# TensorE does the second shared step ahead of the last two output projections, with the last quarter's carried products inside it

## The chip, the cores and the metric
The kernel runs on all 8 cores of one Trainium2 chip. Each core takes one sequence of 512 tokens by 256 channels, with the same weights, and no core talks to another. The metric is the device time of the slowest core in microseconds (us).

## The reference, cut to what matters
A Mamba-2 mixer and a mixture-of-experts layer stand one behind the other, each between a layer norm of its input and one of its output, with a residual.

```python
# mixer, per head h and chunk of tokens:  state S runs from chunk to chunk
y = (C @ B.T * decay) @ (x * dt) + decay_from_start * (C @ S) + x * D
y = rmsnorm(y * silu(z)) * norm_w
x1 = x + layernorm(y @ W_out)
# feed-forward on h = layernorm(x1)
shared = (silu(h @ sh_gate) * (h @ sh_up)) @ sh_down           # 704 wide
routed = sum over 16 experts of comb[e] * ((silu(h @ w_gate[e]) * (h @ w_up[e])) @ w_down[e])
out = x1 + layernorm(routed + sigmoid(h @ sh_gate_w) * shared)
```

comb holds the softmax weights of the best four experts of a token, scaled to a sum of one, and zero elsewhere.

## The kernel before, in words
The 512 tokens are worked in four quarters of 128 tokens (q = 0 to 3). The reference's chunk length does not show; the scan uses quarters as its chunks. For each quarter TensorE (PE) makes the products inside the quarter (`scan_inside`, L1244) and adds what comes from earlier quarters (`scan_carried`, L1229: two matmuls of `state` with `ce`). VectorE (DVE) then adds the skip path (L816) and multiplies by the gate (L825, it writes `yg`). PE multiplies `yg` by the output weights (`project_out`, L1284, four matmuls for a quarter), and DVE takes statistics of it (L832), forms the variance term `ve` (L844), GpSimd (POOL) raises it to the power -0.5 (L421, it writes `rs`), DVE makes the residual (L854, two quarters together), and a second layer norm follows (L864 to L882 on DVE, L427 on POOL, L576 on ScalarE, ACT). `turn_x2(1)` (L1301) turns its result for the third and fourth quarter, ACT copies the high part (L580) and DVE subtracts to get the low part (L886). The sum of squares for the norm of the mixer goes by POOL (L412, L417) and PE (`sum_squares`, L1290) to DVE (L848).

The feed-forward works in steps. A step s is one chunk of 128 hidden units: steps 0 to 5 are the six shared chunks for the first 256 tokens, steps 6 to 11 the same for the last 256 tokens, and then come 22 routed chunks for all 512 tokens. Each factor is split into a high and a low part, so that each product is three matmuls (L1088 to L1090, and L1395 to L1397 for the down product). A step on PE is a gate product (six matmuls), an up product (six matmuls), and two steps later its down product. Between them ACT applies silu (L611, L613), DVE multiplies gate and up (`hidden`, L1002), ACT copies the high part of the result (L623) and DVE makes the low part (`hidden_low`, L1015, it writes `seg_lo`). The weights of a chunk are split by ACT (L562) and POOL (L405). The gate and up products alternate between two pairs of PSUM banks, so step s waits for `hidden` and `hidden_low` of step s - 2.

Every engine executes its own list in the written order; semaphores are the only links. PE's list around the change is: step 0, then the function `rest_of_scan` (through the table `after_up`), then step 1, and so on. The tables `after_up` and `amid_up` name what PE does behind a step's products and between its gate and up products. DVE's list there is:

```python
hidden(0); hidden_low(0)
skip_path(3); gate(3)
out_stats(1)      # waits for both last projections and the sums of squares
hidden(1)
residual(1)
hidden_low(1)
residual_stats(1)
hidden(2)
```

ACT's list there is silu of step 0, squares of quarter 2, `hidden_high(0)`, squares of quarter 3, silu of step 1. The router of the last tokens hangs on `turn_x2(1)`: logits, best four (DVE, L933 to L973), the turned weights `comb_t`, a store to DRAM and broadcast loads back (SyncE, SP, L328 and L336), with loads of expert weights (L318) between them on the same queue.

Of the kernel before, what the change touches and what calls it, by code (L numbers as in the profile page):

```python
# [16 lines left out]
QS = SEQ // P  # L17
# [23 lines left out]
EARLY = SHARED_CHUNKS  # L41
# [3 lines left out]
FIRST_ROUTED = 2 * SHARED_CHUNKS  # L45
# [61 lines left out]
def sandwich_kernel(nc, x, w_in, w_out, small_d, gates_w, moe_w, ident_d, causal_d, later_d, index_d, out):  # L107
# [6 lines left out]
    def sem(name):  # L114
        if name not in sems:
            sems[name] = whole.enter_context(nc.semaphore(name))
        return sems[name]
# [34 lines left out]
    with whole:  # L152
# [119 lines left out]
        def out_cols(q):  # L272
            return p_out[q][:, 0:D_MODEL]
# [24 lines left out]
        with nc.Block() as block:  # L298
# [786 lines left out]
            def _(pe):  # L1085
# [139 lines left out]
                def carried(q, g):  # L1225

                    c = q % 2
                    pair = p_y[c][:].rearrange("p (j g l) -> p g j l", j=2, g=2)[:, g]
                    return nc.tensor.matmul(pair, state[:, g, :], ce[c][:, g], start=False, stop=True, skip_group_check=True)  # L1229
# [21 lines left out]
                def scan_carried(q):  # L1251

                    pe.wait_ge(sem("ce_done"), q)
                    pe.wait_ge(sem("state_done"), q)
                    carried(q, 0)
                    carried(q, 1).then_inc(sem("y_filled"), 1)
# [13 lines left out]
                def project_out(q):  # L1270
                    pe.wait_ge(sem("yg_done"), q + 1)

                    if q == 0:
                        pe.wait_ge(sem("w_o_done"), 1)
                        pe.wait_ge(sem("z_done"), HEADS)
                    elif q == 1:
                        pe.wait_ge(sem("mix_done"), 2)
                        pe.wait_ge(sem("bw_done"), 2)
                    elif q == 2:
                        pe.wait_ge(sem("x1_done"), 1)  # L1280
                    elif q == 3:
                        pe.wait_ge(sem("yg_done"), QS)
                    for h in range(HEADS):
                        last = nc.tensor.matmul(p_v[q], yg[q % 2][:, h, :], w_o[:, h, :], start=(h == 0), stop=(h == HEADS - 1), skip_group_check=True)  # L1284
                    last.then_inc(sem("projected"), 1)

                def sum_squares(q):

                    pe.wait_ge(sem("sq_sum_done"), q + 1)
                    nc.tensor.matmul(p_sq[q // PAIR][:, q % PAIR:q % PAIR + 1], sq_sum[q % 2][:], ones[:], start=True, stop=True, skip_group_check=True).then_inc(sem("sq_filled"), 1)  # L1290
# [136 lines left out]
                def mark(i):  # L1427

                    if i == 0:
                        pe.wait_ge(sem("centred_done"), 1)  # L1430
                    else:
                        pe.wait_ge(sem("spread_made"), 1)
                    nc.tensor.matmul(out_cols(i * PAIR + 1), rows_r[0][:], xt_hi[:, 0, 0:D_MODEL], start=True, stop=True).then_inc(sem("bank_marked"), 1)

                def rest_of_scan():
                    scan_carried(QS - 1)
                    for q in range(PAIR, QS):
                        project_out(q)
                    for q in range(PAIR, QS):
                        sum_squares(q)  # L1440

                after_up = {0: rest_of_scan, EARLY + 2: lambda: mark(0), EARLY + 5: spread_first, FIRST_ROUTED: lambda: mark(1)}
                amid_up = {EARLY: turn_logits, EARLY + 4: turn_comb}

                def down_all(s):
                    half = STEPS[s][1]
# [70 lines left out]
```

## Time and profile before

| what | value |
|---|---|
| three timed runs | 180.58, 180.8, 181.5 us; median 180.8 us |
| span of the profiled execution, slowest core | 179.0 us |
| spans of the eight cores | 178.3 to 179.0 us |
| busy: PE, DVE, ACT, POOL | 167.3, 109.1, 90.7, 85.4 us |
| PE matmuls | 1009 |

The span runs from the first to the last instruction of a core. The profiled execution has no device time of its own beside the three timed runs; the median of those lies 1.8 us above its span, and that is taken as what lies around the span. "Idle before" in a row is the time for which the engine stood still ahead of that instruction, and the arrow names what ended it. Each fp32 matmul of the mixer's end is two records in the trace.

### The profile page before, as it was taken

The page shows a single profiled execution, that of the slowest core. Times are in us where ns is not written, and L with a number is a line of the kernel's source. Part 1 is how long each engine was busy: PE and PEld are TensorE (multiplying, and loading weights), DVE is VectorE, ACT ScalarE, POOL GpSimd, SP SyncE. Part 2 cuts the span into 40 slices and gives each one's busy share as a digit, 9 for nine tenths or more (in the row PEclk, how much of TensorE's full clock was granted, in tenths as well). Part 3 has the DMA queues.
Part 4 walks back from the last instruction along what each step waited for, and adds up shares of the span by engine and source line. Part 5 has one row for each costly group of instructions (what it writes and reads, how often), then busy time and mean ns, then how long its engine had stood idle before and what let it go on. Part 6 is the DMA issues. An engine that isn't in the chain of part 4 may idle for free.

```text
span 179.0 us, 2864 instructions; the slowest of 8 cores (178.3 to 179.0 us)
## 1 busy us (share of the span) xinstructions
PE 167.3 (93%) x1009; PEld 144.6 (81%) x1009; DVE 109.1 (61%) x247; ACT 90.7 (51%) x161; POOL 85.4 (48%) x80
## 2 busy tenths in 40 slices
PE   5999999996889999999999999999999999999960
PEld 4677767894879989978888888888888888888850
DVE  1459988977758459655457764444455545544473
ACT  3484999833824543582265464444444444443321
POOL 7385699866568400164345644444444444440011
PEclk9999999999999999999999999999999999999996
DMA  5881800003422410025858899577668799430003
GB/s 121 190 240 18 244 6 0 2 0 88 115 39 88 114 65 0 2 47 106 234 185 212 177 190 149 153 226 204 154 148 164 136 139 105 132 66 4 0 0 117
DMA packets 11215, 19.61 MB, mean 110 GB/s; under 512 B 1840, under 2 KB 4784, under 8 KB 11200
## 3 DMA queue, kind: packets, MB, share of 16 engines
q1 hardware_dynamic: 10768, 19.27, 47.4%
q10 hardware_dynamic: 432, 0.15, 0.4%
q8 instruction: 8, 0.13, 0.3%
q14 instruction: 7, 0.06, 0.1%
HBM read 18.86 MB, written 0.56 MB: 108 GB/s over the span
## 4 chain that ended last, share of the span: by engine, by line
PE 59%; DVE 11%; DMA 9%; ACT 6%; issue 6%; SPq 3%; POOL 2%; DVEq 1%; POOLq 1%; ACTq 0%
PE bank L1088 12%; PE bank L1090 12%; PE bank L1089 12%; PE bank L1395 6%; PE bank L1396 5%; PE bank L1397 5%; DMA win_raw<-in_W_in 5%; DMA win_raw<-in_moe 3%; PE bank L1284 3%; DVE bank L1002 2%; SPq L336 2%; DVE conv L730 1%; ACT conv L496 1%; DVE seg_lo L1015 1%; PE bank L1244 1%
## 5 line engine op out<-in xcount | busy, mean ns | idle before, releaser
L405 POOL TENSOR_TENSOR w_lo<-win_raw,w_hi 128x768 fp32r<-128x768 f32 x15 | 27.7, 1849 | 35.2 <-ACT w_hi L562 34.6
L623 ACT ACTIVATE seg_hi<-bank 128x512 fp32r<-128x512 f32 (+2 forms) x34 | 17.8, 523 | 43.6 <-DVE bank L1002 43.6
L405 POOL TENSOR_TENSOR win_lo<-win_raw,win_hi 128x768 fp32r<-128x768 f32 (+1 forms) x13 | 23.5, 1806 | 24.5 <-ACT win_hi L562 23.9
L1015 DVE TENSOR_TENSOR seg_lo<-bank,seg_hi 128x512 fp32r<-128x512 f32 (+1 forms) x32 | 19.4, 607 | 16.8 <-ACT seg_hi L623 16.5
L999 DVE TENSOR_TENSOR weighted<-bank,spread 128x512 f32<-128x512 f32 x22 | 15.2, 692 | 23.3 <-ACT bank L613 23.1
L1088 PE MATMUL bank<-xt_hi,win_hi 128*128 128x512 f32 (+1 forms) x76 | 28.2, 371 | 0.3
L1090 PE MATMUL bank<-xt_hi,win_lo 128*128 128x512 f32 (+1 forms) x76 | 27.7, 364 | 0.0
L1089 PE MATMUL bank<-xt_lo,win_hi 128*128 128x512 f32 (+1 forms) x76 | 27.7, 364 | 0.0
L1088 PE MATMUL bank<-xt_hi,w_hi 128*128 128x512 f32 (+1 forms) x70 | 25.4, 362 | 0.0
L1090 PE MATMUL bank<-xt_hi,w_lo 128*128 128x512 f32 (+1 forms) x70 | 25.1, 359 | 0.0
L1089 PE MATMUL bank<-xt_lo,w_hi 128*128 128x512 f32 (+1 forms) x70 | 25.1, 359 | 0.0
L1002 DVE TENSOR_TENSOR bank<-weighted,bank 128x512 f32<-128x512 f32 (+2 forms) x34 | 20.4, 601 | 5.9 <-ACT weighted L611 2.8
L613 ACT ACTIVATE bank<-bank 128x512 f32<-128x512 f32 x22 | 12.8, 584 | 11.8 <-PE bank L1090 11.8
L1395 PE MATMUL bank<-w_hi,seg_hi 128*128 128x256 f32 x60 | 17.0, 283 | 0.0
L1088 PEld LDWEIGHTS bank<-xt_hi,win_hi 128*128 128x128 f32 x76 | 14.3, 188 | 3.3 <-ACT b_tok L547 0.5
L1397 PE MATMUL bank<-w_hi,seg_lo 128*128 128x256 f32 x60 | 16.9, 282 | 0.0
L1396 PE MATMUL bank<-w_lo,seg_hi 128*128 128x256 f32 x60 | 16.9, 281 | 0.0
L1090 PEld LDWEIGHTS bank<-xt_hi,win_lo 128*128 128x128 f32 x76 | 14.3, 188 | 2.5
L1089 PEld LDWEIGHTS bank<-xt_lo,win_hi 128*128 128x128 f32 x76 | 14.3, 188 | 1.8
L1090 PEld LDWEIGHTS bank<-xt_hi,w_lo 128*128 128x128 f32 x70 | 13.2, 188 | 2.1
L1088 PEld LDWEIGHTS bank<-xt_hi,w_hi 128*128 128x128 f32 x70 | 13.2, 188 | 1.7
L1089 PEld LDWEIGHTS bank<-xt_lo,w_hi 128*128 128x128 f32 x70 | 13.2, 189 | 1.6
(207 smaller groups left out, 348.2 us busy)
## 6 DMA issues: line engine op xcount, KB each, us to landing
win_raw<-in_moe SPq DMA_DIRECT2D x27, 384.0 KB, 4.6
spread<-comb_scratch SPq DMA_DIRECT2D x7, 256.0 KB, 6.7
spread<-comb_scratch SPq DMA_DIRECT2D x4, 224.0 KB, 5.3
spread<-comb_scratch SPq DMA_DIRECT2D x4, 192.0 KB, 6.6
spread<-comb_scratch SPq DMA_DIRECT2D x4, 160.0 KB, 4.7
x_in<-in_x SPq DMA_DIRECT2D x2, 256.0 KB, 4.3
win_raw<-in_W_in SPq DMA_DIRECT2D x2, 256.0 KB, 7.5
win_raw<-in_W_in SPq DMA_DIRECT2D x1, 512.0 KB, 9.1
```

The source lines that it names most:

```text
L405: nc.gpsimd.tensor_tensor(w_lo[slot_of(c)][:, w_cols(c)], raw[c % RAW_SLOTS][:, w_cols(c)], f32(w_hi[slot_of(c)][:, w_cols(c)]), ALU.subtr ...
L613: nc.scalar.activation(p_g[b][:], p_g[b][:], ACT.Silu).then_inc(sem("silu_g_done"), 1)
L623: nc.scalar.activation(h_hi[s % H_SLOTS][rows, cols], hidden_bank(s)[rows, cols], ACT.Copy).then_inc(sem("h_hi_done"), 1)
L999: nc.vector.tensor_tensor(weighted[b][:], p_g[b][:], spread[r % SPREAD_SLOTS][:], ALU.mult).then_inc(sem("weighted_done"), 1)
L1002: nc.vector.tensor_tensor(hidden_bank(s)[rows, cols], weighted[b][rows, cols], hidden_bank(s)[rows, cols], ALU.mult).then_inc(sem("hidden_ ...
L1015: nc.vector.tensor_tensor(dst, hidden_bank(s)[rows, cols], f32(h_hi[s % H_SLOTS][rows, cols]), ALU.subtract).then_inc(sem("h_lo_done"), 1)
L1088: nc.tensor.matmul(dst, lh, rh, start=start, stop=False)
L1089: nc.tensor.matmul(dst, lh, rl, start=False, stop=False)
L1090: return nc.tensor.matmul(dst, ll, rh, start=False, stop=stop)
L1395: nc.tensor.matmul(dst, hh[:, tokens(q)], hi, start=(s == (0, EARLY)[q // PAIR] and q % PAIR == 0), stop=False, skip_group_check=True)
L1396: nc.tensor.matmul(dst, hh[:, tokens(q)], lo, start=False, stop=False, skip_group_check=True)
L1397: last = nc.tensor.matmul(dst, hl[:, tokens(q)], hi, start=False, stop=(s in (EARLY - 1, FIRST_ROUTED - 1, len(STEPS) - 1)), skip_group_ch ...
```

## The change
The carried products of the last quarter leave `rest_of_scan` and go between the gate and the up product of step 1. What is left of `rest_of_scan`, the projections of quarters 2 and 3 and their sums of squares, goes from behind step 0 to behind step 1. No instruction is added or removed; the lists of DVE, ACT, POOL and SP stay as they are.

```diff
                 def rest_of_scan():
-                    scan_carried(QS - 1)
                     for q in range(PAIR, QS):
                         project_out(q)
                     for q in range(PAIR, QS):
                         sum_squares(q)
...
-                after_up = {0: rest_of_scan, EARLY + 2: lambda: mark(0), EARLY + 5: spread_first, FIRST_ROUTED: lambda: mark(1)}
-                amid_up = {EARLY: turn_logits, EARLY + 4: turn_comb}
+                after_up = {1: rest_of_scan, EARLY + 2: lambda: mark(0), EARLY + 5: spread_first, FIRST_ROUTED: lambda: mark(1)}
+                amid_up = {1: lambda: scan_carried(QS - 1), EARLY: turn_logits, EARLY + 4: turn_comb}
```

On PE, behind step 0 (whose last rows are bank1 and bank7), the gate product of step 1 (bank4) now stands ahead of the two carried matmuls, and the up product (bank3) behind them:

```order
 L1347 MATMUL bank7<-xt_lo,w_hi0 128x256 x2
+L1088 MATMUL bank4<-xt_hi,w_hi1 128x256 [waits mix_done,x2_lo_done,w_lo_done]
+L1089 MATMUL bank4<-xt_lo,w_hi1 128x256
+L1090 MATMUL bank4<-xt_hi,w_lo1 128x256
+L1088 MATMUL bank4<-xt_hi,w_hi1 128x256
+L1089 MATMUL bank4<-xt_lo,w_hi1 128x256
+L1090 MATMUL bank4<-xt_hi,w_lo1 128x256
 L1229 MATMUL bank2<-ce1,state 128x2x128 [waits state_done,ce_done]
 L1229 MATMUL bank2<-ce1,state 128x2x128
+L1088 MATMUL bank3<-xt_hi,w_hi1 128x256 [waits carry_done]
```

The six gate matmuls moved up past the carried matmuls, the projections and the sums of squares.

On PE, behind the last sum of squares (bank5), the twelve rows of step 1 are gone, and step 2 (bank1) follows at once:

```order
 L1290 MATMUL bank5<-ones,sq_sum0 128x1 [waits sq_sum_done]
 L1290 MATMUL bank5<-ones,sq_sum1 128x1 [waits sq_sum_done]
-L1088 MATMUL bank4<-xt_hi,w_hi1 128x256 [waits mix_done,x2_lo_done,w_lo_done]
-L1089 MATMUL bank4<-xt_lo,w_hi1 128x256
-L1090 MATMUL bank4<-xt_hi,w_lo1 128x256
-L1088 MATMUL bank4<-xt_hi,w_hi1 128x256
-L1089 MATMUL bank4<-xt_lo,w_hi1 128x256
-L1090 MATMUL bank4<-xt_hi,w_lo1 128x256
-L1088 MATMUL bank3<-xt_hi,w_hi1 128x256 [waits carry_done]
```

Everything behind that place keeps its order.

## Rows read from the trace of the kernel before

**Rows 1.** One routed stretch: us, busy PE, PEld, DVE, ACT, POOL, granted clock, DMA.
```profile
120.00:150.00 30.00, 30.00 (x172) 26.18 (x171) 14.75 (x22) 13.62 (x22) 13.11 (x8) 1.00 0.78 152
```

**Rows 2.** PE in order of time: end of step 0 to step 2 (start, duration).
```profile
46.76 0.40 PE L1347 MATMUL bank<-xt_lo,w_hi 128*128 128x256 f32 x2
47.65 1.13 PE L1229 MATMUL bank<-ce,state 128*128 128x256 f32 x4 [0.49 <-DVE ce L798]
48.62 1.89 PE L1284 MATMUL bank<-w_o,yg 128*128 128x256 f32 x8
51.13 1.96 PE L1284 MATMUL bank<-w_o,yg 128*128 128x256 f32 x8 [0.62 <-DVE yg L825]
52.94 0.50 PE L1290 MATMUL bank<-ones,sq_sum 128*128 128x1 f32 x4
53.30 0.37 PE L1088 MATMUL bank<-xt_hi,w_hi 128*128 128x256 f32 x1
...
54.09 0.28 PE L1088 MATMUL bank<-xt_hi,w_hi 128*128 128x256 f32 x1
...
54.80 0.28 PE L1088 MATMUL bank<-xt_hi,w_hi 128*128 128x256 f32 x1
```

**Rows 3.** DVE in order of time, from the last skip path to `hidden_low(1)`.
```profile
49.57 0.69 DVE L816 TENSOR_TENSOR bank<-bank,xd 128x512 f32<-128x512 f32 x1
...
54.12 0.68 DVE L844 SCALAR_TENSOR_TENSOR ve<-sse,mv 128x2 f32<-128x2 f32 x1
55.07 0.43 DVE L1002 TENSOR_TENSOR bank<-weighted,bank 128x256 f32<-128x256 f32 x1 [0.28 <-PE bank L1090]
55.61 0.88 DVE L854 SCALAR_TENSOR_TENSOR x<-bank,rs,x_in 128x256 f32<-128x256 f32 x2
56.41 0.42 DVE L1015 TENSOR_TENSOR seg_lo<-bank,seg_hi 128x256 fp32r<-128x256 f32 x1
```

**Rows 4.** POOL in order of time: chunks 1 and 2, then chunk 3 and the power.
```profile
43.30 3.61 POOL L405 TENSOR_TENSOR w_lo<-win_raw,w_hi 128x768 fp32r<-128x768 f32 x2 [0.60 <-DVE xn L882]
...
52.95 1.83 POOL L405 TENSOR_TENSOR win_lo<-win_raw,win_hi 128x768 fp32r<-128x768 f32 x1
54.87 0.70 POOL L421 TENSOR_TENSOR rs<-ve,power 128x2 f32<-128x2 f32 x1
```

**Rows 5.** DVE: the same variance term of the first two quarters.
```profile
38.15 0.16 DVE L844 SCALAR_TENSOR_TENSOR ve<-sse,mv 128x2 f32<-128x2 f32 x1
```

**Rows 6.** PE: up product of step 3, `turn_x2(1)`, down product of step 4.
```profile
57.66 0.28 PE L1088 MATMUL bank<-xt_hi,win_hi 128*128 128x256 f32 x1
...
60.97 0.60 PE L1301 MATMUL bank<-ident,xn 128*128 128x128 f32 x4
...
64.25 0.38 PE L1395 MATMUL bank<-win_hi,seg_hi 128*128 128x256 f32 x1
64.48 0.28 PE L1396 MATMUL bank<-win_lo,seg_hi 128*128 128x256 f32 x1
```

**Rows 7.** ACT in order of time, from step 3's silu to the turned rows.
```profile
59.16 0.60 ACT L576 ACTIVATE xn<-x,shift,rs 128x256 f32<-128x256 f32 x1 [0.93 <-DVE shift L879]
59.67 0.36 ACT L611 ACTIVATE weighted<-bank 128x256 f32<-128x256 f32 x1
60.53 0.39 ACT L623 ACTIVATE seg_hi<-bank 128x256 fp32r<-128x256 f32 x1 [0.49 <-DVE bank L1002]
61.16 0.38 ACT L629 ACTIVATE logit_rows<-bank 36x256 f32<-36x256 f32 x1 [0.25 <-PE bank L1123]
61.60 0.60 ACT L580 ACTIVATE xt_hi<-bank 128x512 fp32r<-128x512 f32 x1
```

**Rows 8.** The chain of work that ended last, 76 to 90 us, in order of time.
```profile
76.39 1.58 DMA comb_scratch<-comb_t
...
81.02 5.79 DMA win_raw<-in_moe
...
89.76 0.47 PE bank L1088
```

## The prediction
> **What bounds the kernel now.** I read the page first, for which engine fills the span, then the busy times by stretch, then PE's list in order of time around the edit, and last DVE, POOL and ACT around each place where PE waits or is waited for. In the routed half PE is busy for all of 30.00 us of a stretch of 30.00 us at a granted clock of 1.00 [rows 1]; there only fewer PE instructions, or an earlier start, can shorten the time. The edit takes no instruction away, so all that it can bring is an earlier start. Between step 0 and step 2 PE has two holes. Step 0's last two matmuls start at 46.76, matmuls of 256 columns follow each other by 0.12 (six take 0.71, from 54.09 to 54.80), so PE is free at 47.00 and stands until the carried products at 47.65. The third quarter's projection starts at 48.62; the fourth's eight records run from 51.13 to the sums of squares at 52.94, 1.81 for a quarter, so PE is free at 48.62 + 1.81 = 50.43 and stands until 51.13 [rows 2]. The holes are 0.65 and 0.70, together 1.35 us. Step 1's twelve matmuls, which follow from 53.30 to 54.80, take 1.50, and have work to fill both.
>
> **PE after the edit, up to step 2.** The gate product of step 1 starts at 47.00 if its inputs are there: POOL ended the low parts of chunks 1 and 2 at 43.30 + 3.61 = 46.91 [rows 4], and it needs chunk 1, the earlier of the two. Six matmuls make 47.71. The carried products could start at 47.65, so they don't wait; they took 48.62 - 47.65 = 0.97 and end at 48.68. The up product takes 0.79 rather than 0.71, since the first fp32r matmul behind fp32 ones costs 0.08 more (six from 53.30 to 54.09 are 0.79), and ends at 49.47. The third projection ends at 51.28. The fourth may start from 51.13 and so doesn't wait; it ends at 53.09, the sums of squares (0.36) at 53.45. Step 2 starts at 53.45 in place of 54.80: **1.35 us earlier** [rows 2].
>
> **What the edit makes late.** The carried products end 0.06 later. DVE's skip path waits for them, but started only at 49.57 [rows 3], nearly a microsecond behind their end at 48.62; it hides that. The projections and sums end 0.15 later (53.09 against 52.94, and 53.45 against 53.30), and for them DVE does wait: statistics, then the variance term, then POOL's power, the residual, the second norm, `turn_x2(1)`. Does the 0.15 travel down that chain? The variance term started at 54.12 and took 0.68, where the same instruction of the first half took 0.16 [rows 3, 5]. It ended at 54.80, and POOL's split of chunk 3 ended at 52.95 + 1.83 = 54.78 [rows 4]: it seems held for as long as POOL worked. POOL's start doesn't hang on this edit, since that split stands ahead of the power and behind squares of the same `yg`. Issued at 54.27, the variance term should still end at 54.80, so up to 0.68 - 0.16 = 0.52 us of lateness is free. I take 0 for it; the other end is 0.15.
> By the Trainium skill (SBUF — State Buffer, "Practical consequences"), a DVE instruction with two SBUF inputs contends with a GpSimd instruction that reads SBUF, and the second one is blocked until the first is done. The two forms here fit that rule, and the trace agrees with 0.68 against 0.16. With the rule the lateness costs nothing; if the 0.68 had another cause, it would cost 0.15.
>
> **Where the 1.35 is given back.** First place: step 3's up product, which overwrites the bank that `hidden_low(1)` reads. Step 2's matmuls take 0.08 + 1.42 = 1.50 and end at 54.95, step 0's down product (six, 0.71) at 55.66, step 3's gate product at 56.37. `hidden_low(1)` stands on DVE behind `residual(1)`, which waits for POOL's power from 54.87 to 55.57; it started at 56.41 and ended at 56.83 [rows 3, 4]. None of that moves: `hidden(1)`, which waited 0.28 for PE at 55.07, will start about 54.82, but the residual keeps its 55.61. So PE stands from 56.37 to 56.87 and goes on there instead of at 57.66 [rows 6]: 0.79 of the 1.35 is left. A restart costs 0.11 (after the wait at 64.25 the second matmul came after 0.23 and not 0.12 [rows 6]), which leaves 0.68. `turn_x2(1)` then starts at 60.97 - 0.68 = 60.29; its input was ready at 59.16 + 0.60 = 59.76 [rows 7].
>
> Second place: ACT's copy of the turned rows (L580). Ahead of it stand step 3's high part, which started at 60.53 and hangs on that same unmoved DVE chain, and the copy of the logits. ACT's next instruction starts 0.09 before the listed end of the one before (59.16 + 0.60 against 59.67), so the logits' copy starts at 60.53 + 0.30 = 60.83 and the turned rows' copy at 60.83 + 0.29 = 61.12, in place of 61.60 [rows 7]. **0.48 us is left.** With whole durations it would be 61.30 and a gain of 0.30; if ACT did not hold it at all, PE's 0.68.
>
> From there the low part of the turned rows, the products of step 4, its low part and PE's wait at 64.25 [rows 6] hang on that copy and move with it. Behind them come logits, router, `comb_t`, its store at 76.39, the broadcast loads and the weight load behind them on the same queue (81.02, 5.79 us) and PE at 89.76 [rows 8]. Each link of this chain is released by the one before, the loads too, so the shift passes through. Then PE is full [rows 1], and carries it to the end.
>
> **The sum.** Against the profiled execution: 179.0 + 0 (instructions) - 1.35 (holes) + 0.56 (wait for `hidden_low(1)`) + 0.11 (restart) + 0.20 (ACT) = 178.5 us. The runs' median lies 1.8 above that execution's span, and that part has nothing of the edit: 180.8 - 0.5 = **180.3 us**. 0.5% of this kernel is 0.9 us, about what a measurement can tell from no change; so this forecast is a small gain that counts as the same. Its own range is 0.15 (ACT with whole durations, 0.30, and the late projections not hidden, 0.15) to 0.68, that is 180.1 to 180.7. Chance 0.60.
>
> **Rivals.**
> (a) The whole 1.35 arrives: 179.45. It needs `hidden_low(1)` and ACT's copy not to hold PE. Against it: `hidden_low(1)` waits in DVE's list behind the residual, and nothing of POOL's power moves. For it: PE fills the end, and a shorter hole by way of `hidden(1)` could let the DVE chain run a little sooner than I see. Chance 0.12.
> (b) The gain is used up before it arrives: 180.8. Two ways: the chain by DRAM behind `comb_t` ends when a load lands, and this load took 5.79 us [rows 8] for reasons of traffic that an earlier start need not improve; or the power of the last quarters is late by 0.5. Chance 0.18.
> (c) Slower: the late projections. If PE couldn't fill the holes, the whole 1.50 of step 1 would stand ahead of them. The variance term would issue at 55.62, past POOL's split, end at 55.78 and not 54.80, and be 0.98 late. That lateness reaches step 3's high part on ACT (61.51) and the turned rows' copy (62.10 against 61.60): +0.5, **181.3 us**. It decides from the point where the lateness, less the free 0.52, exceeds the 0.48 gained, so from a lateness of 1.0 us. I work out 0.15, since the rows show the inputs of the gate product and of the carried products in time. Chance 0.10, and half of it for a result over 0.5%.
>
> **How the numbers follow.** Faster by over 0.5% (below 179.9) is (a) with a little of my own case's far end: 0.13. Slower by over 0.5% (above 181.7) is half of (c) and a little for what I don't see: 0.06. Within 0.5%: 0.81. The range takes in (a) at 179.45, my case, and (b) with 0.3 above it for the scatter of runs (one of the three of before lay 0.2 below the median, one 0.7 above it): 179.4 to 181.1. It leaves (c) out.
>
> **What would show it.** In the changed profile: PE's idle ahead of L1229 and of the second L1284 group gone; step 2 at about 53.45; the variance term (L844) longer by its lateness in reverse, about 0.53, and ending at 54.80; L421 still at 54.87 and L1015 at 56.41; a new idle of 0.5 on PE ahead of L1088, released by DVE `seg_lo` L1015; ACT's L580 at about 61.1, with no idle ahead; `comb_t` stored at about 75.9; PE at 89.3 into the third routed step. I am wrong if L421 starts later than 54.9, if the new PE wait is longer than 0.6, or if L580 moves but the store of `comb_t` doesn't.

## The result and the profile after

The changed kernel ran in 180.49 us (median of 8) beside 181.0 us for the kernel before (median of 8, in the same sessions). The ratio is 0.9963, 95% interval 0.9946 to 0.998: 0.7 us faster, between 0.4 and 1.0 us, and inside the 0.5% within which the forecast put it. The forecast was a gain of 0.5 us. Two of the eight executions of the changed kernel (183.89 and 196.27 us) and the profiled one of `lo3_before` were in the chip's slower state, in which some cores show a lower granted clock (0.82 at 196.27 us); every ratio and interval is of fast executions alone.

The profiled execution spans 178.8 us on its slowest core (177.9 to 178.8 over the cores; before, 178.3 to 179.0). Its slowest core is another one, and that core began step 0 later: the last two matmuls of step 0 start at 47.10 there and at 46.76 in [rows 2]. So 0.34 is taken from a time of these rows before it is held against a row of before.

PE from the end of step 0 to step 2 in the changed kernel, in order of time (start, duration, engine, line), as in [rows 2]:

```profile
47.10 0.40 PE L1347 MATMUL bank<-xt_lo,w_hi 128*128 128x256 f32 x2
47.34 0.28 PE L1088 MATMUL bank<-xt_hi,w_hi 128*128 128x256 f32 x1
...
48.05 1.07 PE L1229 MATMUL bank<-ce,state 128*128 128x256 f32 x4
48.77 0.47 PE L1088 MATMUL bank<-xt_hi,w_hi 128*128 128x256 f32 x1
49.08 0.28 PE L1089 MATMUL bank<-xt_lo,w_hi 128*128 128x256 f32 x1
...
49.69 3.75 PE L1284 MATMUL bank<-w_o,yg 128*128 128x256 f32 x16
53.28 0.50 PE L1290 MATMUL bank<-ones,sq_sum 128*128 128x1 f32 x4
53.64 0.37 PE L1088 MATMUL bank<-xt_hi,w_hi 128*128 128x256 f32 x1
...
57.21 0.39 PE L1088 MATMUL bank<-xt_hi,win_hi 128*128 128x256 f32 x1 [0.47 <-DVE seg_lo L1015]
...
60.63 0.60 PE L1301 MATMUL bank<-ident,xn 128*128 128x128 f32 x4
...
64.05 0.38 PE L1395 MATMUL bank<-win_hi,seg_hi 128*128 128x256 f32 x1 [0.22 <-DVE seg_lo L1015]
```

No row from 47.34 to 53.64 lists an idle time, and the two projections are one run of 16 records. But the fourth projection still starts when its input is there. In a view of PE that begins at 51.58 its eight records stand alone, and DVE's row above them is the instruction that made its input:

```profile
50.64 0.69 DVE L825 TENSOR_TENSOR yg<-bank,gate_z 128x512 f32<-128x512 f32 x1
...
51.48 1.97 PE L1284 MATMUL bank<-w_o,yg 128*128 128x256 f32 x8
```

51.48 - 0.34 = 51.14, and it was 51.13 in [rows 2]. The third projection begins at 49.69 and, by the spacing of its records, would leave PE free at 51.42, so 0.06 of the second hole is left. Step 2 starts at 53.64 - 0.34 = 53.30, 1.50 us earlier than in [rows 2]. Then comes a wait that the kernel before did not have: 0.47 in its row, ahead of step 3's up product, until `hidden_low(1)` (L1015).

DVE, POOL and ACT of the changed kernel around the same places, to be held against [rows 3, 4, 7]:

```profile
54.46 0.67 DVE L844 SCALAR_TENSOR_TENSOR ve<-sse,mv 128x2 f32<-128x2 f32 x1
55.05 0.42 DVE L1002 TENSOR_TENSOR bank<-weighted,bank 128x256 f32<-128x256 f32 x1
55.95 0.88 DVE L854 SCALAR_TENSOR_TENSOR x<-bank,rs,x_in 128x256 f32<-128x256 f32 x2 [0.47 <-POOL rs L421]
56.74 0.41 DVE L1015 TENSOR_TENSOR seg_lo<-bank,seg_hi 128x256 fp32r<-128x256 f32 x1
```

```profile
53.29 1.82 POOL L405 TENSOR_TENSOR win_lo<-win_raw,win_hi 128x768 fp32r<-128x768 f32 x1
55.21 0.70 POOL L421 TENSOR_TENSOR rs<-ve,power 128x2 f32<-128x2 f32 x1
```

```profile
60.86 0.38 ACT L623 ACTIVATE seg_hi<-bank 128x256 fp32r<-128x256 f32 x1 [0.50 <-DVE bank L1002]
61.15 0.36 ACT L629 ACTIVATE logit_rows<-bank 36x256 f32<-36x256 f32 x1
61.41 0.58 ACT L580 ACTIVATE xt_hi<-bank 128x512 fp32r<-128x512 f32 x1
```

The profile's chain of the changed kernel goes through POOL here and not through DVE's variance term:

```profile
53.33 1.78 POOL win_lo L405
...
55.21 0.70 POOL rs L421
```

With 0.34 taken off, POOL's power (54.87), `hidden_low(1)` (56.40) and step 3's high part on ACT (60.52) stand where they stood. What moved is only what PE gives: `hidden(1)` is 0.36 earlier and no longer waits for PE, and ACT runs its three copies back to back, so that L580 starts at 61.07 and not at 61.60. The rest of the chain, from the store of `comb_t`, follows it:

```profile
76.19 1.59 DMA comb_scratch<-comb_t
...
80.88 5.87 DMA win_raw<-in_moe
...
89.71 0.47 PE bank L1088
```

With 0.34 taken off: 75.85, 80.54 and 89.37, against 76.39, 81.02 and 89.76 in [rows 8]: 0.54, 0.48 and 0.39 earlier.

To compare kernels without such shifts, the table takes, on each core, the times from the start of step 0's first matmul of `xt_lo` by `w_hi` (L1089, 46.17 on the core of [rows 2]) to five later events, and gives the median over the eight cores. Up to the store of `comb_t` single cores differ from it by up to 0.06 us, with one exception: one core of "late4" is 0.31 later from L421 on. Behind the store the cores spread, since loads from DRAM stand in that chain: the last matmul's row of before runs from 126.60 to 127.50.

| kernel | sums of squares | POOL L421 | ACT L580 | store of comb_t | last PE | time and ratio to before |
|---|---|---|---|---|---|---|
| before | 6.77 | 8.71 | 15.44 | 30.24 | 126.81 | |
| changed | 6.77 | 8.71 | 14.91 | 29.70 | 126.15 | 180.49, 0.9963 (0.9946 to 0.998) |
| first_hole | 6.77 | 8.71 | 14.89 | 29.69 | 126.04 | 180.09, 0.9975 (0.9963 to 0.9986) |
| second_hole | 7.33 | 8.76 | 14.96 | 29.74 | 126.12 | 180.18, 0.9973 (0.9959 to 0.9988) |
| late4 | 7.09 | 8.71 | 14.89 | 29.70 | 126.27 | 179.94, 0.9967 (0.9951 to 0.9983) |
| late12 | 8.05 | 9.47 | 15.66 | 30.45 | 126.86 | 181.17, 1.0028 (1.001 to 1.0046) |
| low_first | 6.77 | 8.71 | 15.00 | 29.79 | 126.24 | 180.26, 0.9968 (0.9949 to 0.9987) |
| turn_first | 6.77 | 8.70 | 14.63 | 29.43 | 125.83 | 179.88, 0.9960 (0.9946 to 0.9975) |
| lo3_early | 6.77 | 8.19 | 14.38 | 29.16 | 125.55 | 179.49, 0.9936 (0.9919 to 0.9954) |
| lo3_early_trap | 7.58 | 9.00 | 15.19 | 29.97 | 126.71 | 180.5, 0.9987 (0.9976 to 0.9999) |
| lo3_before | 6.77 | 8.19 | 15.43 | 30.23 | 126.69 | 180.89, 1.0004 (0.9991 to 1.0017) |
| lo3_turn (turn first and early split) | 6.77 | 8.19 | 14.12 | 28.91 | 125.27 | 179.51, 0.9934 (0.9916 to 0.9951) |

The kernel before had a median of 180.64, 180.65 and 180.75 in the three sessions of the experiments. In the changed kernel L580 and the store are 0.53 and 0.54 earlier, on every core; the last matmul is 0.66 earlier by the medians, of which the last 0.12 lies within the spread behind the loads.

### The profile page after: what moved, and what is told of

Same layout as the page of the kernel before. It is cut to its first block, busy times and chain, and to the rows that moved or that the text cites. A ratio compares the mean times of both kernels' runs of the same rounds, so it can differ in the third digit from the quotient of the medians.

```text
span 178.8 us, 2864 instructions; the slowest of 8 cores (177.9 to 178.8 us)
## 1 busy us (share of the span) xinstructions
PE 167.9 (94%) x1009; PEld 145.3 (81%) x1009; DVE 109.4 (61%) x247; ACT 90.2 (50%) x161; POOL 85.2 (48%) x80
## 4 chain that ended last, share of the span: by engine, by line
PE 53%; DVE 9%; DMA 9%; POOL 8%; issue 8%; ACT 6%; SPq 3%; POOLq 1%; DVEq 0%; ACTq 0%
PE bank L1088 11%; PE bank L1090 11%; PE bank L1089 11%; PE bank L1395 5%; DMA win_raw<-in_W_in 5%; PE bank L1396 5%; PE bank L1397 5%; DMA win_raw<-in_moe 3%; POOL w_lo L405 3%; POOL win_lo L405 2%; PE bank L1284 2%; DVE bank L1002 2%; SPq L336 2%; DVE conv L730 1%; ACT conv L496 1%
## 5 line engine op out<-in xcount | busy, mean ns | idle before, releaser
L1015 DVE TENSOR_TENSOR seg_lo<-bank,seg_hi 128x512 fp32r<-128x512 f32 (+1 forms) x32 | 19.4, 607 | 16.8 <-ACT seg_hi L623 16.5
L1089 PE MATMUL bank<-xt_lo,win_hi 128*128 128x512 f32 (+1 forms) x76 | 27.6, 363 | 0.0
L1089 PE MATMUL bank<-xt_lo,w_hi 128*128 128x512 f32 (+1 forms) x70 | 25.2, 359 | 0.0
L1089 PEld LDWEIGHTS bank<-xt_lo,win_hi 128*128 128x128 f32 x76 | 14.3, 189 | 1.9
L1089 PEld LDWEIGHTS bank<-xt_lo,w_hi 128*128 128x128 f32 x70 | 13.2, 188 | 1.7
```

The lines of the kernel that those rows point to most:

```text
L1015: nc.vector.tensor_tensor(dst, hidden_bank(s)[rows, cols], f32(h_hi[s % H_SLOTS][rows, cols]), ALU.subtract).then_inc(sem("h_lo_done"), 1)
L1089: nc.tensor.matmul(dst, lh, rl, start=False, stop=False)
```

## The experiments

### Only the first hole filled

```diff
-after_up = {0: rest_of_scan, ...
-amid_up = {EARLY: turn_logits, ...
+after_up = {...
+amid_up = {1: rest_of_scan, EARLY: turn_logits, ...
```

`rest_of_scan` here still begins with the carried products.

> The kernel before, with all of rest_of_scan (the carried products too) between the gate and the up product of step 1, so that only PE's first hole (0.65) is filled and the 0.7 ahead of the fourth projection stays. Theory (the DVE and POOL chain behind the last projections and ACT's order set what is left of a gain): step 2 starts 0.65 to 0.7 earlier than before, PE hardly waits ahead of the up product of step 3, ACT's copy of the turned rows (L580) comes 0.5 earlier, and the time is that of the changed kernel, 0.5 us under before. Rival (time follows how much of the holes is filled): 0.65 of 1.5 filled, so about 0.2 us under before, with L580 0.2 earlier.

Measured: 0.9975 (0.9963 to 0.9986), 0.45 us under before; L580 at 14.89, 0.55 earlier, the same as in the changed kernel. PE of this kernel, in order of time:

```profile
47.92 1.08 PE L1229 MATMUL bank<-ce,state 128*128 128x256 f32 x4
48.84 1.89 PE L1284 MATMUL bank<-w_o,yg 128*128 128x256 f32 x8
51.36 1.97 PE L1284 MATMUL bank<-w_o,yg 128*128 128x256 f32 x8 [0.62 <-DVE yg L825]
53.16 0.50 PE L1290 MATMUL bank<-ones,sq_sum 128*128 128x1 f32 x4
```

The second hole is whole (0.62), and PE's wait ahead of step 3's up product does not appear. So filling the second hole bought nothing that reaches L580: it turned into the wait for `hidden_low(1)`. The intervals of the two times overlap.

### Only the second hole filled

```diff
-after_up = {1: rest_of_scan, ...
-amid_up = {1: lambda: scan_carried(QS - 1), EARLY: turn_logits, ...
+after_up = {0: lambda: scan_carried(QS - 1), 1: rest_of_scan, ...
+amid_up = {EARLY: turn_logits, ...
```

> The changed kernel with the carried products back behind step 0 and all of step 1 behind them: only the second hole is filled, and the last projections end 0.65 to 0.8 later than before. Theory (DVE's variance term L844 is held until POOL's split ends, so 0.52 of lateness is free): L844 shrinks to about 0.16, POOL's power L421 starts 0.15 to 0.3 later, the time is 0.25 to 0.4 us under before. Rival (the long L844 is not a hold that hides lateness): L421 starts 0.65 to 0.8 later and the time is 0.1 to 0.3 us over before.

Measured: 0.9973 (0.9959 to 0.9988), 0.5 us under before, a little more than expected. The sums of squares are 0.56 later (0.65 to 0.8 expected), and L421 only 0.05 later:

```profile
54.52 0.16 DVE L844 SCALAR_TENSOR_TENSOR ve<-sse,mv 128x2 f32<-128x2 f32 x1
```

```profile
52.79 1.82 POOL L405 TENSOR_TENSOR win_lo<-win_raw,win_hi 128x768 fp32r<-128x768 f32 x1
54.76 0.70 POOL L421 TENSOR_TENSOR rs<-ve,power 128x2 f32<-128x2 f32 x1
```

The variance term came just as POOL ended its split and lasted 0.16 and not 0.67. Of 0.56 lateness 0.51 was hidden. The rival without cover is ruled out. What covers is left open here: the hold on L844, or only that POOL's own list has the split ahead of L421, so that L421 can't start before the split's end in any case.

### Lateness added on purpose

Four or twelve matmuls of 256 columns into a bank that is idle there, whose result nobody reads:

```diff
 def rest_of_scan():
+    for _ in range(4):    # 12 in the other kernel
+        nc.tensor.matmul(bank[6][:, 0:D_MODEL], rows_r[0][:], xt_hi[:, 0, 0:D_MODEL], start=True, stop=True)
     for q in range(PAIR, QS):
```

> The changed kernel with four extra matmuls of 256 columns into an idle bank ahead of the last two projections: 0.47 us more lateness for the DVE chain, and no work of use. Theory (0.52 of lateness is hidden by POOL's split): L844 lasts about 0.2, POOL's power L421 does not move, L580 does not move, and the time is that of the changed kernel, 0.5 us under before. Rival (no cover): L421 and L580 0.47 later, the time equal to before.

> The changed kernel with twelve extra matmuls of 256 columns ahead of the last two projections: 1.42 us more lateness. Theory: the first 0.52 is hidden, the other 0.9 goes one to one through POOL's power, ACT's copy of the turned rows and the router to the end, so the time is 0.9 over the changed kernel and about 0.35 over before. Rival (PE's own slack absorbs it, the chain doesn't reach the end): the time of the changed kernel. Rival (no cover at all): 1.4 over the changed kernel, 0.9 over before.

Measured: with four, the sums are 0.32 later (0.47 expected), L421 and L580 don't move on seven of the eight cores, and the time (0.9967) is that of the changed kernel. With twelve, the sums are 1.28 later (1.42 expected; in both kernels the fourth projection now runs without the short wait for its input that the changed kernel has), L421 0.76 and L580 0.75 later than in the changed kernel: 1.28 - 0.52 = 0.76. The time is 1.0028 (1.001 to 1.0046), 0.5 over before, a bit above the 0.35 expected; the store of `comb_t` is 0.21 later than before, and the interval of the time begins at 0.18. DVE with four and with twelve:

```profile
54.05 0.34 DVE L844 SCALAR_TENSOR_TENSOR ve<-sse,mv 128x2 f32<-128x2 f32 x1
```

```profile
55.65 0.16 DVE L844 SCALAR_TENSOR_TENSOR ve<-sse,mv 128x2 f32<-128x2 f32 x1
```

L844 gives up just the 0.33 by which it is issued later, down to its own 0.16, and the lateness beyond that reaches L580 (0.75), the store (0.75) and the last matmul (0.71). This is the mechanism of rival (c): with enough lateness the kernel is slower. Where it turns was not measured; from the 0.52 covered and the 0.53 gained an estimate is a lateness of 1.05.

### The new wait removed

```diff
-                residual(1)
                 hidden_low(1)
+                residual(1)
```

> The changed kernel with hidden_low(1) ahead of residual(1) in DVE's list, so that PE's new wait ahead of step 3's up product (0.47) goes away and the second norm's chain starts later. Theory (that wait is not what costs; the chain through the residual to ACT's L580 is): the wait is gone, residual L854 and L580 come 0.3 to 0.35 later than in the changed kernel, and the time is 0.3 over it, 0.2 under before. Rival (the wait is the loss): 0.4 to 0.5 under the changed kernel, 1.0 under before.

Measured: 0.9968, no gain over the changed kernel. The waits of PE in this kernel hold none ahead of step 3's up product; it came back in two places, ahead of step 4's gate product, and as a longer wait (0.46 and not 0.22) at the place of the last row of PE above (engine, line, releaser: total, times, longest):

```profile
PE bank L1395 <- DVE seg_lo L1015: 0.5, 1, 0.5
...
PE bank L1088 <- DVE bank L1002: 0.2, 1, 0.2
```

L580 is 0.09 later than in the changed kernel, where I had expected 0.3: the residual starts 0.31 later, but DVE then no longer has `hidden_low(1)` between it and the statistics. The rival, that this wait is the loss, falls; my size for the harm was too big, since I charged `hidden_low(1)` ahead of the residual and left it behind the residual as well.

### The second place: ACT's order

```diff
-                        route(0)
                         turn_x2(1)
+                        route(0)
...
-                        route_rows(0)
                         high_x2(1)
+                        route_rows(0)
```

`route(1)` on PE also waits for the first logits' copy.

> The changed kernel with turn_x2(1) ahead of route(0) on PE and the turned rows' copy (L580) ahead of the logits' copy on ACT; route(1) now waits for the first logits' copy. Theory (ACT's order is the second place where the lead is given back): L580 starts 0.25 to 0.3 earlier, right behind step 3's high part, and the time is 0.25 under the changed kernel, 0.8 under before. Rival (nothing on ACT holds the lead, the DVE chain alone does): no change against the changed kernel.

Measured: 0.9960 (0.9946 to 0.9975), 0.7 us under before; L580 0.28 earlier than in the changed kernel. The time is not to be told from the changed kernel's; the 0.28 is shown by the profile, on every core. ACT's order of time shows it right behind step 3's high part:

```profile
60.28 0.39 ACT L623 ACTIVATE seg_hi<-bank 128x256 fp32r<-128x256 f32 x1 [0.49 <-DVE bank L1002]
60.56 0.59 ACT L580 ACTIVATE xt_hi<-bank 128x512 fp32r<-128x512 f32 x1
61.04 0.37 ACT L629 ACTIVATE logit_rows<-bank 36x256 f32<-36x256 f32 x1
```

### The hold taken away: POOL's split of chunk 3 earlier

POOL of the changed kernel stood idle for 2.1 us ahead of the squares of the third quarter. The split goes there, and a small DVE instruction with two SBUF inputs (L858) goes out of its way:

```diff
                 low_weights(2)
+                low_weights(3)
                 squares(2)
                 squares(3)
-                low_weights(3)
...
                 gate(2)
-                token_offset(0)
...
                 gate(3)
+                token_offset(0)
                 out_stats(1)
```

> The changed kernel with POOL's split of chunk 3 ahead of squares(2), where POOL stood idle for 2.1 us, and with DVE's token_offset(0), which reads two SBUF tensors, moved behind gate(3), out of that split's time. Theory (the variance term is held by POOL's split for 0.52, and the chain behind it is what binds): L844 lasts 0.16, POOL's power L421 starts 0.52 earlier, PE's wait ahead of step 3's up product falls to about 0.1, L580 comes 0.5 earlier, and the time is 0.5 under the changed kernel, 1.0 under before (179.6 beside a before of 180.6). Rival (PE's lead is what limits, or L844 is long for another cause): L844 still 0.68, or no change in the time.

> The same early split of chunk 3 on POOL, but token_offset(0) left where it is, ahead of hidden(0) on DVE, which now falls into the split. Theory (a DVE instruction with two SBUF inputs is held while POOL reads SBUF): L858, 0.15 long before, lasts about 1.1, hidden(0), the skip path and the gate of the last quarter come about 1.0 later, the fourth projection waits again, L421 starts 0.4 later than in the changed kernel, and the time is 0.1 to 0.2 under before. Rival (no such hold): L858 stays at 0.15 and the time is that of the kernel with the moved token_offset.

Measured, with both edits: 0.9936 (0.9919 to 0.9954), 1.16 us under before. L421 is 0.52 earlier and L580 0.53 earlier than in the changed kernel, and PE's wait ahead of step 3's up product is gone. L421 could start earlier for two reasons that this edit doesn't part: POOL has no split ahead of it, and L844 is not held. With POOL's edit alone 0.9987 (0.9976 to 0.9999): nearly all is lost. L858 and L844 of the first kernel, then L858 of the second with what follows it, and POOL's split of the second:

```profile
50.96 0.15 DVE L858 TENSOR_TENSOR offset<-mv,rs 128x2 f32<-128x2 f32 x1
...
54.17 0.16 DVE L844 SCALAR_TENSOR_TENSOR ve<-sse,mv 128x2 f32<-128x2 f32 x1
```

```profile
48.60 1.06 DVE L858 TENSOR_TENSOR offset<-mv,rs 128x2 f32<-128x2 f32 x1
49.59 0.42 DVE L1002 TENSOR_TENSOR bank<-weighted,bank 128x256 f32<-128x256 f32 x1
```

```profile
47.82 1.83 POOL L405 TENSOR_TENSOR win_lo<-win_raw,win_hi 128x768 fp32r<-128x768 f32 x1 [0.50 <-ACT win_hi L562]
```

L858 works on 2 elements per partition. It takes 0.15 in the first kernel, where POOL stands idle beside it, and 1.06 here: it ends at 49.66, as POOL's split ends at 47.82 + 1.83 = 49.65. Behind it on DVE stand `hidden(0)`, the skip path and the last gate, so that the fourth projection waits 0.71 again and L421 comes 0.29 later than in the changed kernel.

### Does the early split help without the change? And both helps together

> The kernel before, PE's list untouched, with only POOL's split of chunk 3 ahead of squares(2) and token_offset(0) behind gate(3). Theory (two limits lie one behind the other: before the change PE's own list binds, and only once PE is early does the DVE and POOL chain bind): L421 starts 0.52 earlier, but L580 stays within 0.1 of before, since turn_x2(1) keeps its place in a full PE list, and the time is that of before within 0.1 us. Rival (the two edits add up, 0.5 each): 0.5 us under before.

> The changed kernel with both helps: POOL's early split of chunk 3 with token_offset(0) moved, and turn_x2(1) ahead of route(0) on PE with the turned rows' copy ahead of the logits' copy on ACT. Theory (step 3's high part on ACT stands ahead of L580 in both, so each help is worth what it was alone): L580 starts 1.3 earlier than before, the time is 0.25 under the kernel with the early split alone, 1.3 us under before. Rival (with the early split PE's turn waits for its input, and nothing is left to gain): the time of the early split alone.

Measured, the kernel before with the early split: 1.0004 (0.9991 to 1.0017), no change. L421 is 0.52 earlier, and L580 stays at 15.43. DVE has the variance term early and then waits 0.79 for PE, and ACT's copies wait for PE too (core 0):

```profile
54.61 0.16 DVE L844 SCALAR_TENSOR_TENSOR ve<-sse,mv 128x2 f32<-128x2 f32 x1
55.56 0.43 DVE L1001 TENSOR_TENSOR bank<-weighted,bank 128x256 f32<-128x256 f32 x1 [0.79 <-PE bank L1090]
```

```profile
61.63 0.38 ACT L629 ACTIVATE logit_rows<-bank 36x256 f32<-36x256 f32 x1 [0.43 <-PE bank L1123]
62.06 0.60 ACT L580 ACTIVATE xt_hi<-bank 128x512 fp32r<-128x512 f32 x1
```

So the two don't add up, they gate each other: the edit of POOL moves L580 by 0.01 before this change and by 0.53 after it.

Measured, both helps on the changed kernel: L580 at 14.12, 1.32 earlier than before, and the last matmul 0.28 earlier than with the early split alone (125.27 against 125.55). The time, 0.9934 (0.9916 to 0.9951), is not to be told from that of the early split alone, 0.9936; the last 0.26 at L580 is shown by the profile and not by the clock. Against the changed kernel either one is ahead by the profile (0.6 and 0.9 at the last matmul); the intervals of their ratios still touch its own, 0.9946 to 0.998.

## Why the prediction was right, point by point

**Two holes of 1.35 us that step 1 fills.** Right, but step 2 came 1.50 and not 1.35 earlier. **The 0.15 of lateness is the term that was mis-sized: it is 0**, and the reading behind it, that the fourth projection doesn't wait, was wrong. It starts 4.97 after the table's zero in the kernel before, in the changed one and in first_hole, on all cores within 0.01, because its `yg` ends at 4.82 in all three. Up to there PE was faster than I said in two terms. The carried products and the up product took 1.64 (48.05 to 49.69) and not 1.76; the 0.97 for the first was read behind a wait and ahead of other fp32 matmuls. And I took 1.81 for either projection, which is the spacing of the fourth behind its wait; by the spacing of the third's records it is 1.73. So PE was ready 0.06 before the fourth projection could start, and what I called lateness went into that gap. It did not touch the forecast, since I had the lateness covered.

**The variance term is held, and 0.52 of lateness is free.** In the changed kernel itself there was no lateness to hide, and L844 kept its 0.67 where I had said 0.53. That lateness is covered was shown by adding it: 0.32 and 0.56 moved L421 by 0 and 0.05, 1.28 moved it by 0.76. That POOL's split holds L844 is shown by the split moved away (0.16) and by the split moved onto another such instruction (L858 from 0.15 to 1.06). This agrees with the rule of the Trainium skill (SBUF — State Buffer, "Who interferes with whom", "Practical consequences") which the prediction named; that it is the read of SBUF, and not something else of that split, no run here parts. DVE instructions that read one of two inputs from PSUM keep 0.42 while POOL splits: L1015 in the kernel before, and the multiply of `hidden(0)` in lo3_early (48.24, inside a split from 47.46 to 49.29). But the prediction leaves out POOL's own list. L421 stands there behind that split, which ends at 54.78, so it could not have started earlier even with L844 at 0.16 and no hold at all; the 0.15 would have been a cost only if L844 took 0.68 whatever POOL did. So the hold on L844 costs this kernel nothing that the runs show, and by the order of POOL's list it is the split's place ahead of L421 that sets it.

**The first place of giving back: `hidden_low(1)`.** Right in place, and PE goes on at 56.87, as said. The size is 0.63 and not 0.50 when it is counted as the prediction counts (from the last start, 56.46, plus 0.12 to 57.21), longer by 0.13, about what step 2 came earlier than forecast; the 0.47 of the row counts from the listed end. And the sum's terms of 0.56 and 0.11 are not costs of their own: with this wait taken away L580 comes 0.09 later and not earlier, and the time stays, since the wait shows the same chain that holds ACT's copy.

**The second place: ACT's L580.** Said 61.12, measured 61.07. `turn_x2(1)` starts at 60.29, as said. The order of turn and logits, on PE and ACT together, cost 0.28: with the turn first L580 is that much earlier.

**The shift reaches the end.** Right up to the store of `comb_t`, 0.54 on every core. Behind it PE is 0.39 earlier by the rows shown (89.37, 89.3 said), and the last matmul 0.66 by the medians. The 0.7 of the timed runs is more than 0.5, but their interval starts at 0.4; what happens between the store and the end lies within the spread between cores and was not settled.

**The rivals.** (a) The whole lead arrives: no, the chain kept 0.96 of the 1.50; with POOL's split and the order of the turn mended 1.3 of it arrives at L580 and at the store. (b) The gain is used up: no. (c) Slower by late projections: late12 shows the mechanism with a lateness of 1.28; this change makes none.

## What to carry to other kernels

A hole that is filled on the busiest engine is worth what the next chain leaves of it: work out when each later wait's releaser stands ready before adding up the holes, and look for what all of them hang on, here POOL's split of a chunk ahead of a power of 2 elements. When a row of the changed kernel starts at exactly its old time, ask what still gates it, even if no idle time is listed. When two chains run side by side within half a microsecond, an edit that helps the shorter one measures as nothing, and is worth keeping for the day when the longer one is shortened. An instruction that lasts several times longer in one place than in another can be a wait that no list of waits shows.

## What the runs showed of the hardware

In lo3_early_trap a DVE instruction of 2 elements per partition with both inputs in SBUF lasted 1.06 us and ended with POOL's instruction that was reading SBUF; its row has no idle time ahead of it, and the list of waits does not name POOL. The order of matmul kinds mattered by tenths of a microsecond: the same two fp32 matmuls of 256 columns took 0.97 behind a wait and ahead of fp32 ones, 0.92 without the wait (first_hole), and 0.72 (0.78 behind a wait, 47.50 to 48.28 in second_hole) ahead of an fp32r one, whose successor then comes 0.31 later and not 0.12. Why, no run shows.
